# Last stage of a fused kernel: quantisation moved behind the next tile's first product, output eviction moved to ScalarE, residual added by DMA

## The edit

- DVE quantises tile t-1 in step t, behind the product of tile t and ahead of its centring; before, it quantised tile t at the end of step t. The mixing of tile t+4 moves behind the centring of tile t.
- PE runs the first layer of tile t+1 ahead of the first transposes of tile t-1.
- The output of tile t-2 leaves PSUM on ACT as `ps_z` times `beta`; DVE's eviction, which also added x1, is gone. The SyncE queue first writes x1 (with b2 added) into `out`, and a GpSimd DMA with accumulation then adds the product there.
- ACT's first transposed half of tile NT-2 is evicted at the same place as those of the others.

```diff
--- before.py
+++ after.py
@@ -1386,19 +1386,21 @@
                         sp.wait_ge(s["summed"], 2 * (t - RING + 1))
                     sp.dma_start(x1[:, t], yshared[t]).then_inc(s[f"base_in{t % RING}"], 16)
 
-                def store(t):
-                    sp.wait_ge(s["out_ready"], t + 1)
-                    sp.dma_start(out[t], out_sb[:, t % 2]).then_inc(s[f"out{t % 2}"], 16)
+                def lay_base(t):
+                    sp.wait_ge(s[f"b2_added{t % 2}"], 16 * (t // 2 + 1))
+                    wait(sp, s[f"out_base{t % 2}"], 16 * (t // 2))
+                    sp.dma_start(out[t], x1[:, t]).then_inc(s[f"out_base{t % 2}"], 16)
 
                 for t in range(-LEAD, LAST + 1):
-                    if there(t - 2):
-                        store(t - 2)
+                    if there(t - 1):
+                        lay_base(t - 1)
                     if t + LEAD + RING >= RING and there(t + LEAD + RING):
                         base(t + LEAD + RING)
                     if t == 1 - LEAD:
                         sp.dma_start(lng_sb[:], lng.to_broadcast([P, INNER])).then_inc(s["rows_in"], 16)
                         sp.dma_start(lnb_sb[:], lnb.to_broadcast([P, INNER])).then_inc(s["rows_in"], 16)
                 for p in range(2):
+                    sp.wait_ge(s[f"out_base{p}"], 16 * NT // 2)
                     sp.wait_ge(s[f"out{p}"], 16 * NT // 2)
 
             @block.gpsimd
@@ -1421,8 +1423,13 @@
 
                 def add_b2(t):
                     pool.wait_ge(s["sigx"], t + 1)
-                    wait(pool, s["out_ready"], t - 1)
+                    wait(pool, s[f"b2_added{t % 2}"], 16 * (t // 2))
                     pool.dma_start(x1[:, t], b2.to_broadcast([P, C]), accum_op=ALU.add).then_inc(s[f"b2_added{t % 2}"], 16)
+
+                def store(t):
+                    pool.wait_ge(s["out_ready"], t + 1)
+                    pool.wait_ge(s[f"out_base{t % 2}"], 16 * (t // 2 + 1))
+                    pool.dma_start(out[t], out_sb[:, t % 2], accum_op=ALU.add).then_inc(s[f"out{t % 2}"], 16)
 
                 def step(t):
                     if there(t - 1):
@@ -1431,6 +1438,8 @@
                     if there(t):
                         pool.wait_ge(s["mid"], 4 * t + 4)
                         pool.tensor_tensor(col(rstd, t), col(msv, t), half[:, 0:1], ALU.pow).then_inc(s["rstd"], 1)
+                    if there(t - 2):
+                        store(t - 2)
                     g = t + LEAD - 1
                     if there(t + LEAD + 2):
                         gather(t + LEAD + 2)
@@ -1500,8 +1509,6 @@
                         act.activation(junk[:, 1], hid5[:, (t - 1) % 2], ACT.Square, accum_out=col(hsum, t - 1)).then_inc(s["sq"], 1)
                         act.wait_ge(s["sq"], 2 * t - 1)
                         act.activation(col(ms2, t - 1), col(hsum, t - 1), ACT.Copy, bias=EPS, scale=1.0 / INNER).then_inc(s["sq"], 1)
-                    if t == NT - 1:
-                        turned_half(t - 1, 0)
                     if there(t):
                         act.wait_ge(s["silu2"], t + 1)
                         act.activation(hid5[:, p], pre[:], ACT.Gelu, scale=col(halfalpha, t), accum_out=col(gsum, t)).then_inc(s["mid"], 1)
@@ -1513,7 +1520,13 @@
                         act.activation(junk[:, 0], hid5[:, p], ACT.Square, bias=col(negmu, t), accum_out=col(vsum, t)).then_inc(s["mid"], 1)
                         act.wait_ge(s["mid"], 4 * t + 3)
                         act.activation(col(msv, t), col(vsum, t), ACT.Copy, bias=EPS, scale=1.0 / INNER).then_inc(s["mid"], 1)
-                    if there(t - 1) and t != NT - 1:
+                    if there(t - 2):
+                        o = t - 2
+                        act.wait_ge(s["down_done"], o + 1)
+                        act.wait_ge(s["beta"], o + 1)
+                        wait(act, s[f"out{o % 2}"], 16 * (o // 2))
+                        act.activation(out_sb[:, o % 2], ps_z[:], ACT.Copy, scale=col(beta, o)).then_inc(s["out_ready"], 1)
+                    if there(t - 1):
                         turned_half(t - 1, 0)
                     g = t + LEAD - 1
                     if there(g):
@@ -1596,26 +1609,18 @@
                         wait(dve, s["mid"], 4 * t - 3)
                         dve.scalar_tensor_tensor(out=pre[:], in0=hid5[:, p], scalar=1.0, in1=ps_i[:],
                                                  op0=ALU.add, op1=ALU.mult).then_inc(s["silu2"], 1)
+                    if there(t - 1):
+                        quantise(t - 1)
                     if t == 0:
                         combine(LEAD - 1)
                         alphas(group_of[LEAD - 2])
-                    elif there(g):
-                        mix(g)
-                    if there(t - 2):
-                        o = t - 2
-                        dve.wait_ge(s["down_done"], o + 1)
-                        dve.wait_ge(s["beta"], o + 1)
-                        dve.wait_ge(s[f"b2_added{p}"], 16 * (o // 2 + 1))
-                        wait(dve, s[f"out{p}"], 16 * (o // 2))
-                        dve.scalar_tensor_tensor(out=out_sb[:, p], in0=ps_z[:], scalar=col(beta, o), in1=x1[:, o],
-                                                 op0=ALU.mult, op1=ALU.add).then_inc(s["out_ready"], 1)
                     if there(t):
                         if t == 0:
                             dve.wait_ge(s["rows_in"], 32)
                         dve.wait_ge(s["mid"], 4 * t + 2)
                         dve.scalar_tensor_tensor(out=pre[:], in0=hid5[:, p], scalar=col(negmu, t), in1=lng_sb[:],
                                                  op0=ALU.add, op1=ALU.mult).then_inc(s["centred"], 1)
-                    if t == 0:
+                    if there(g):
                         mix(g)
                     if there(t + LEAD):
                         combine(t + LEAD)
@@ -1628,27 +1633,30 @@
                         dve.wait_ge(s["rstd"], t + 1)
                         dve.scalar_tensor_tensor(out=hid5[:, p], in0=pre[:], scalar=col(rstd, t), in1=lnb_sb[:],
                                                  op0=ALU.mult, op1=ALU.add).then_inc(s["normed"], 1)
-                        dve.wait_ge(s["normed"], t + 1)
-                        dve.tensor_reduce(col(amax2, t), hid5[:, p], AX_X, ALU.max, apply_absolute_value=True).then_inc(s["tail"], 1)
-                        dve.wait_ge(s["tail"], 3 * t + 1)
-                        dve.tensor_scalar(col(m2, t), col(amax2, t), 1.0 / 127.0, TINY / 127.0, ALU.mult, ALU.max).then_inc(s["tail"], 1)
-                        dve.wait_ge(s["tail"], 3 * t + 2)
-                        dve.reciprocal(col(quant2, t), col(m2, t)).then_inc(s["tail"], 1)
-                        dve.wait_ge(s["tail"], 3 * t + 3)
-                        wait(dve, s["h_turned"], 2 * t)
-                        if t < NT - 1:
-                            dve.tensor_scalar(hq[:], hid5[:, p], col(quant2, t), ROUND16, ALU.mult, ALU.add).then_inc(s["hq"], 1)
-                        else:
-                            for h in range(2):
-                                v = slice(h * INNER // 2, (h + 1) * INNER // 2)
-                                dve.tensor_scalar(hq[:, v], hid5[:, p, v], col(quant2, t), ROUND16,
-                                                  ALU.mult, ALU.add).then_inc(s["hq"], 1)
-                            dve.wait_ge(s["h_turned"], 2 * NT)
-                            wait(dve, s["down_done"], t)
-                            dve.tensor_scalar(hqT[:, IK // 2:], ps_k2, -ROUND16, None, ALU.add).then_inc(s["last_half"], 1)
                     if there(g) and g in ends_group:
                         scales(group_of[g])
                         alphas(group_of[g])
+
+                def quantise(t):
+                    p = t % 2
+                    dve.wait_ge(s["normed"], t + 1)
+                    dve.tensor_reduce(col(amax2, t), hid5[:, p], AX_X, ALU.max, apply_absolute_value=True).then_inc(s["tail"], 1)
+                    dve.wait_ge(s["tail"], 3 * t + 1)
+                    dve.tensor_scalar(col(m2, t), col(amax2, t), 1.0 / 127.0, TINY / 127.0, ALU.mult, ALU.max).then_inc(s["tail"], 1)
+                    dve.wait_ge(s["tail"], 3 * t + 2)
+                    dve.reciprocal(col(quant2, t), col(m2, t)).then_inc(s["tail"], 1)
+                    dve.wait_ge(s["tail"], 3 * t + 3)
+                    wait(dve, s["h_turned"], 2 * t)
+                    if t < NT - 1:
+                        dve.tensor_scalar(hq[:], hid5[:, p], col(quant2, t), ROUND16, ALU.mult, ALU.add).then_inc(s["hq"], 1)
+                    else:
+                        for h in range(2):
+                            v = slice(h * INNER // 2, (h + 1) * INNER // 2)
+                            dve.tensor_scalar(hq[:, v], hid5[:, p, v], col(quant2, t), ROUND16,
+                                              ALU.mult, ALU.add).then_inc(s["hq"], 1)
+                        dve.wait_ge(s["h_turned"], 2 * NT)
```

(6 more changed lines are left out.)

## What the kernel has to compute

```python
def act_quant(x):
    scale = 127.0 / clip(max(abs(x), axis=-1), 1e-05)
    return clip(round(x * scale), -128.0, 127.0) / scale
def bitlinear158(x, w, b):              # w is rounded to -1, 0, 1 times a scale
    xq = act_quant(rms_norm(x))
    return einsum('bsd,od->bso', xq, weight_quant(w)) + b
def L1_ffn(x, w1, b1, ln_g, ln_b, w2, b2):
    h = silu(bitlinear158(x, w1, b1))
    h = gelu(h)
    h = layer_norm(h, ln_g, ln_b)
    return bitlinear158(h, w2, b2)
x = x + L1_ffn(L1_cond(x, ...), w1, b1, ln_g, ln_b, w2, b2)
```

## The kernel as it stood

| | |
|---|---|
| median of 3 runs | 1025.34 us (1020.77 to 1025.99) |
| the profiled execution, its own time | 1023.86 us |
| its span in the profile | 1022.1 us |
| mean granted TensorE clock | 0.916 |
| busy, share of the span: PE / DVE / ACT / POOL | 76% / 84% / 49% / 38% |
| last stage, first product of tile 0 to that of tile 15 | 771.2 to 998.6 us |

### Its profile

How to read it: one execution, slowest core, us unless ns; L and a number is a source line. 1 busy time by engine, 2 the same in 40 slices (tenths; PEclk the granted TensorE clock), 3 DMA queues, 4 the chain that set the end, 5 groups by cost and what they waited for, 6 DMA issues and landing times. The chain is left out here.

```text
span 1022.1 us, 14732 instructions
## 1 busy us (share of the span) xinstructions
PE 780.0 (76%) x3742; PEld 560.0 (55%) x3760; DVE 855.6 (84%) x941; ACT 499.9 (49%) x812; POOL 389.7 (38%) x305
## 2 busy tenths in 40 slices
PE   1127649879799848999899989999934776876765
PEld 1116537667677647787676767867722333433332
DVE  7998969899972128999898899999948999999886
ACT  3433642423212224445354554443337888978884
POOL 3863432523337842217062172230154545532211
PEclk9999759979889959999999999999966999888998
DMA  3326842422006464656666577463366334431111
GB/s 125 102 78 236 285 148 104 154 84 82 1 36 247 185 218 138 201 181 194 198 188 224 191 222 250 157 227 122 102 211 192 97 89 114 96 80 31 41 42 42
DMA packets 66824, 146.00 MB, mean 143 GB/s; under 512 B 8310, under 2 KB 8310, under 8 KB 66492
## 3 DMA queue, kind: packets, MB, share of 16 engines
q1 hardware_dynamic: 55004, 112.68, 33.3%
q0 software_dynamic: 9728, 25.17, 9.8%
q10 hardware_dynamic: 2016, 7.34, 2.2%
HBM read 103.75 MB, written 41.42 MB: 142 GB/s over the span
## 5 line engine op out<-in xcount | busy, mean ns | idle before, releaser
L1058 POOL TENSOR_TENSOR wul<-rawu,wuh 128x704 f32 x60 | 110.0, 1866 | 202.2 <-ACT wuh L1102 202.2
L1302 PE MATMUL ps_o<-wd,bh 128*128 (+1 forms) x276 | 130.2, 608 | 6.2 <-ACT y_sb L1097 3.3
L1291 PE MATMUL ps<-wuh,ah 128*128 x376 | 128.6, 342 | 1.9 <-issue 1.0
L1291 PE MATMUL ps<-wuh,al 128*128 x376 | 122.9, 327 | 0.0
L1291 PE MATMUL ps<-wul,ah 128*128 x376 | 122.9, 327 | 0.0
L809 PE MATMUL ps_u<-xh,s13h 128*128 128x512 f32 x160 | 71.2, 445 | 37.9 <-DVE hf L646 19.7
L1678 PE MATMUL ps_i<-wq,xqT 128*128 128x512 bf16 x254 | 74.0, 457 | 31.7 <-DVE pre L1597 31.5
L1302 PEld LDWEIGHTS ps_o<-wd,bh 128*128 128x128 f32 (+1 forms) x276 | 49.9, 194 | 53.8 <-issue 53.5
L1732 PE MATMUL ps_z<-wq,hqT 128*128 128x512 bf16 x241 | 60.7, 408 | 20.7 <-ACT hqT L1467 18.7
L1291 PEld LDWEIGHTS ps<-wuh,ah 128*128 128x128 f32 x376 | 72.7, 193 | 4.4 <-issue 4.3
L1291 PEld LDWEIGHTS ps<-wul,ah 128*128 128x128 f32 x376 | 73.1, 194 | 0.2 <-issue 0.2
(11 more groups left out here) (239 smaller groups left out, 2116.2 us busy)
## 6 DMA issues: line engine op xcount, KB each, us to landing
rawu<-w SPq DMA_DIRECT2D x60, 352.0 KB, 3.6
rows_in<-xslots SPq DMA_DIRECT2D x47, 256.0 KB, 3.6
yslots<-y_sb SPq DMA_DIRECT2D x47, 256.0 KB, 3.6
xslots<-zero SPq DMA_DIRECT2D x9, 1280.0 KB, 6.4
k_in<-kT SPq DMA_DIRECT2D x32, 256.0 KB, 3.3
wd<-w SPq DMA_DIRECT2D x32, 256.0 KB, 2.8
piece<-wp SPq DMA_DIRECT2D x16, 512.0 KB, 4.4
raw<-wp ACTq DMA_DIRECT2D x14, 512.0 KB, 4.0
```

What stands on the lines that cost most here:

```text
L1058: pool.tensor_tensor(buffer(wul, n, j), rawu[:, j], f32(buffer(wuh, n, j)), ALU.subtract).then_inc(s["pool_lo"], 1)
L1291: last = pe.matmul(ps[:, p, 0:F], l_[:, p, c], r_, start=(c == 0 and k == 0), stop=(c == CK - 1 and k == 2))
L1302: last = pe.matmul(ps[:], bh[0:r, p, f], buffer(wd, n, f)[0:r], start=f == 0, stop=f == FT - 1)
```

## Measured

The kernel now needs 0.65% more time.

The changed kernel took 1029.66 us (median of 14 runs, 1025.02 to 1033.38) against 1023.30 us before (14 runs, 1019.77 to 1026.16). The ratio is 1.0065, with a 95% interval of 1.0049 to 1.0081: slower by 5 to 8 us.

The account below looks back on a forecast made before the run. VectorE was taken to bound the last stage before, at 15.2 us a tile; after, a loop through ScalarE would hold that period. 1025.3 - 3 - 3 + 3 was given as about 1022.5 us, range 1013 to 1031.

Parts of the forecast that it names:

- The end: After the last tile's product: about 3 us longer, as it waits for the previous tile's quantisation and GpSimd's accumulating transfer replaces a plain store.
- Tiles 1 to 10: Middle tiles of the last stage: claimed to stay as they were, give or take 0.2 us each.
- The loop through ScalarE: Middle tiles: ScalarE's tanh of x1 (tile t+5) precedes tanh of t+1 and needs VectorE's combination, now behind quantisation; 15.2 us.
- the gain that VectorE's own work promised: Last stage: a tile would lose 1.2 us, over 15 tiles some 17 us; the forecast did not expect it.
- strongest way to slower: GpSimd's store delays powers needed every second tile; slower loop adds 0.8 us to ten tiles, end 3 more: 1033 us; slower 0.20.
- Tile 0: First tile of the last stage: no quantisation ahead of tile 1's product, so about 3 us saved.
- Tiles 11 to 14: Late tiles of the last stage: no combination there, so about 3 us saved together.

## Looking back

### Why the prediction was wrong

1022.5 us was forecast, a gain of 3 us, and the kernel came out 0.65% slower, 1029.66 against 1023.30 us: inside the stated range, but on the side that had been given a chance of 0.20. (The forecast's terms add up to 1022.3.) The main cause is the new output path, in which ScalarE evicts, SyncE lays x1 down and a GpSimd transfer with accumulation adds the product. With the new order but the old output path the kernel took 1017.21 us (ratio 0.9943), and with the old order but the new output path 1031.19 us (1.0068). Most of the loss stands at the very end: with the last tile alone evicted by VectorE and stored by SyncE as before, the rest as changed, the kernel took 1022.99 us (0.9989).

The two halves of the change also hurt each other. In the traces the new output path lengthens the stage by 7.5 us in the old order (250.9 to 258.4) and by 11.4 us in the new one (244.8 to 256.2). Most of the difference lies in GpSimd's queue, as the second point below tells.

The steps of the forecast, one by one, by the traces of before and after. A tile is counted from VectorE's first product of it (`pre<-hid,ps_i`) to that of the next:

- **The end (tile 15's product to the end of the span) was put at 3 us longer and came out 8.3 longer.** This is the step that failed most: the GpSimd issue and accumulating transfer behind the last eviction were priced far too low. 5.9 of the 8.3 us stand behind the last second layer, a stretch that grew from 3.2 to 9.2 us. It was in fact 0.9 us until GpSimd began, a landing 4.3 us after the issue started in place of 2.0, and a closing wait of 3.1 in place of 0.2. That last item was in no row of before, because no GpSimd transfer had stood last. With a plain transfer of the last tile from GpSimd the stretch was still 7.4 us, with the one from SyncE 3.3, so the queue costs more than the accumulation. The other 2.3 us stand ahead of it: quantisation of tile 14 now runs inside the last tile, its second layer starts 10.7 us behind tile 15's product in place of 8.0, and the last transposes wait for it. It lasts 6.6 us (6.2 before). Both start, after a TensorE wait of 4.5 us (4.9 before), at a granted clock of 0.5, which is 1.2 of 2.4 GHz, so the lateness is new and the low clock is not. With the old output path and the new order this stretch was still 1.4 us longer than before, which belongs to the reordering.
- **Tiles 1 to 10 were put at no change and took 5.2 us more.** With the new order and the old output path they took 154.6 us against 154.1 before and 159.3 after, so 4.7 of the 5.2 us go with the output path. The loop through ScalarE that was foreseen is there. Quantisation ahead of combination makes ScalarE's tanh of x1 late, and this holds the five tiles that wait for nothing from GpSimd at 15.3 us (forecast: 15.2, by a sum of rows; before: 14.9). When that tanh was moved one tile later, three of them took 13.9 us and two 14.7 and 14.9, so the gain that VectorE's own work promised did go there. What was left out of the sum is GpSimd's queue: the powers that VectorE needs at every second tile stand behind the new store. In three tiles VectorE waited 2.4 us for them, and the tile took 17.2 in place of 15.9 us. With the store moved behind the powers those tiles took 15.4 us. The forecast had this mechanism as its strongest way to slower, with 8 us in ten tiles and 3 us more at the end; it came out at 5.2 us and 5.3 us more.
- **Tile 0 was put at 3 us of gain and gave 3.0.** It has no quantisation ahead of tile 1's product. With the old output path it gave 2.9, so the gain is that of the reordering.
- **Tiles 11 to 14 were put at 3 us of gain and gave 5.1.** They combine nothing, so the loop through the combination is open there; VectorE still waited 0.6 to 1.6 us a tile for the tanh. With VectorE's eviction kept in place the same tiles took 52.0 us against 52.1, so here too the whole gain is that of the reordering, and the eviction moved to ScalarE gave nothing.

Together: -3.0 + 5.2 - 5.1 + 8.3 = +5.4 us (+5.3 before rounding), where -3 + 0 - 3 + 3 = -3 had been forecast. The ratio says +5.0 to +8.3 us. The mistake was to sum VectorE's and ScalarE's loops from rows and to leave GpSimd's queue, which got one more instruction in every tile, as a remark. Before, the powers were ready 1.6 us ahead of their use, and VectorE's quantisation stood in between. The reordering alone took that slack away (VectorE then waited 0.4 us for them), and the new store behind it turned this into 2.4 us. With the old order and the new output path the wait was 0.6 us, and the long tiles took 16.6 us.

Why GpSimd's own operations lengthened can be read in the same traces. The small power `rstd` took 0.54 us in tile 0, beside VectorE's mixing (one of its inputs lies in PSUM), and 1.77 when it started within VectorE's centring, ending 0.4 us behind it; the second gather took 0.99 us ahead of the normalisation and 2.87 beside it. The Trainium skill, "SBUF — State Buffer", section "SBUF: two separate sides", says that VectorE and GpSimd share a pair of ports as an exclusive lock, which a VectorE operation with two SBUF inputs takes against a GpSimd operation that reads SBUF. Centring and normalisation are such operations, and the rows agree with it; no run took the second input away to prove it. The gather of 0.99 us ran beside VectorE's combination, which has two SBUF inputs too, but had started 0.03 us ahead of it; so what goes with a long GpSimd operation in these rows is a VectorE operation that had already begun.

On the end, the Trainium skill, "DMA: Bandwidth & Descriptors", section "SWDGE vs HWDGE vs iDMA", says that accumulation during a transfer can only be issued from GpSimd, whose descriptors are written by software, with a slower setup. The traces agree on the slower setup: issue and gap took 0.9 and 0.9 us against 0.33 and under 0.1 for SyncE.

What the closing wait of 3.1 us consists of stays open. It was there in all traces whose last transfer was GpSimd's, and 0.2 us in all whose last one was SyncE's.

### What to carry to other kernels

A step moved off the busiest engine is worth what the next wait of that engine leaves of it: here an eviction of 0.74 us was given away in a place where VectorE waited anyway (for gelu's mean in the old order, for tanh in the new one), and its new home put an instruction ahead of a result that VectorE needs. Ask of each queue that receives work what stands behind it in program order and who waits for that, the GpSimd queue above all. Ask it again after a reordering, since work that moves away from between a result and its use takes the slack with it. And treat the last tile by itself: here the store cost 1.4 us in each of three tiles, little in the others and 6 us in the last, so the last one should take the path that lands and closes soonest.

### What the runs showed of the hardware

- Where the last transfer came from GpSimd's queue, the closing of the program waited 3.1 us (five traces), and where it came from SyncE 0.2 us (three traces); it was 3.1 us with accumulation and without.
- In the changed kernel an accumulating store of 256 KB from GpSimd landed 3.8 to 4.3 us after its issue started, 4.3 us the last one. As the last transfer of the program a plain store of the same size landed in 2.3 us from GpSimd and in 2.0 us from SyncE.
- GpSimd's issue of the same gather took 0.99 us or 2.87 us, by whether it started before VectorE's normalisation (SBUF inputs, 2.34 us) or during it.
